# Edge records of a graph network: the first maps of two edge groups are multiplied side by side in TensorE's rows

## The chip, the cores and the metric

The kernel is one program on one core of a Trainium2 chip. The metric is the time of the program on the device, in microseconds. The kernel before took 5859.91 us (median of three runs, 5856.71 to 5860.44).

## The reference, cut to what matters

The reference is a network of eight layers over 3125 nodes and 50000 edges. The change touches one small part of it, the edge filters of the seventh layer, which the kernel computes near its start because they need nothing but the edges' own attributes:

```
def ssp(x):
    return jax.nn.softplus(x) - LOG2
W = ssp(edge_attr @ mlp_w1 + mlp_b1) @ mlp_w2 + mlp_b2     # 50 -> 256 -> 256, for 50000 edges
W = W * C[:, None]
```

`edge_attr` has 50 numbers an edge, and both maps are in float32. The factor C and the use of W come much later in the kernel.

## The kernel before, in words

The function `make_records` computes W (without C) for all edges, joins to each edge's 256 numbers four fields that were sorted earlier (`fld`), and writes the record of 260 numbers to its sorted place in DRAM. It is a stage of its own: a barrier of all engines ends it, and the sum over edges of the first layer follows. The 50000 edges are cut in 391 chunks of 128, four chunks make a group of 512 edges, and there are 98 groups (NGR).

The engines run their own programs and meet by semaphores:

- SP loads the weights and then, group by group, the transposed attributes `attr` (50 partitions by 512 edges) into a ring of three buffers (L400 to L407).
- TensorE's `hidden(g)` (L416) multiplies the attributes by the first weights: two calls, one for each half `c` of the 256 hidden features, each 50 rows by 512 columns. A float32 call is two weight loads and two matmul instructions in the trace, called passes here. The output `ps_h` has two buffers, `g % 2`, of two PSUM banks each. `filters(g)` (L424) multiplies by the second weights: eight calls, 16 passes of 256 columns. The order is hidden(0), hidden(1), a small product for the offsets (L433), and then filters(0), hidden(2), filters(1), hidden(3) and so on.
- ScalarE computes log(1 + exp(-|v|)) of a group in four instructions: Abs of each half (L451), each as soon as its call of `hidden` is done, then Exp (L454) and Ln (L456) over both.
- VectorE adds max(v, 0), read again from `ps_h`, in two instructions (L473), which makes `hs` and frees that buffer of `ps_h`. In its order, `shifted(g + 1)` stands ahead of the two instructions (L485) that add the offset to the filters of group g and write them to `rec`.
- GpSimd sends each chunk's records to DRAM by an indirect DMA (L494), four a group.

What `hidden(g + 2)` waits for is that `hs` of group g is done, since it writes the same buffer of `ps_h`.

Of the kernel before, what the change touches and what calls it, by code (L numbers as in the profile page):

```python
# [17 lines left out]
N, D, E = 3125, 256, 50000  # L18
P = 125
NT = N // P  # L20
G = 4
EC = (E + 127) // 128
NGR = (EC + G - 1) // G
# [14 lines left out]
def stage(k):  # L38

    return Stage(k)  # L40
# [336 lines left out]
def make_records(k, fld, slot_i, attr_t, m_w1, m_b1, m_w2, m_b2, noise):  # L377

    nc = k.nc
    K1, GE = 50, G * 128  # L380
    R = 3
    with stage(k) as s:
        attr = s.sb("attr", [K1, R, GE])
        hid, hs = s.sb("hid", [128, 2, 2, GE]), s.sb("hs", [128, 2, 2, GE])
        minus_b1, floor = s.sb("minus_b1", [128, 2]), s.sb("floor", [128, 2, 128])
        rec = s.sb("rec", [128, R, G, RW])
        w1, b1 = s.sb("w1", [K1, D]), s.sb("b1", [128, 2])
        w2, b2 = s.sb("w2", [128, 2, D]), s.sb("b2", [128, D])
        ps_h, ps_f = s.ps("ps_h", [128, 2, 2, 512]), s.ps("ps_f", [128, 2, G, D])
        w_in, hid_mm, hid_act, hid_exp, hid_ln, hs_done, fil_mm, rec_done = (  # L390
            s.sem(n) for n in ("w_in", "hid_mm", "hid_act", "hid_exp", "hid_ln", "hs_done", "fil_mm", "rec_done"))
        attr_in, sent = ([s.sem(f"{n}{j}") for j in range(R)] for n in ("attr_in", "sent"))
        noise_in, floored, floor_mm, offset = (s.sem(n) for n in ("noise_in", "floored", "floor_mm", "offset"))
        with s.block() as block:
            @block.sync
            def _(sp):
                with nc.allow_non_contiguous_dma(reason="one number a node"):
                    sp.dma_start(k.key[:], noise.rearrange("(t p) -> p t", p=P)).then_inc(noise_in, 16)
                sp.wait_ge(noise_in, 16)
                sp.dma_start(w1[:], m_w1).then_inc(w_in, 16)  # L400
                sp.dma_start(b1[:], m_b1.rearrange("(c p) -> p c", p=128), allow_slow_non_contiguous=True).then_inc(w_in, 16)
                sp.dma_start(w2[:], m_w2.rearrange("(c p) f -> p c f", p=128)).then_inc(w_in, 16)
                sp.dma_start(b2[:], m_b2.partition_broadcast(128)).then_inc(w_in, 16)
                for g in range(NGR):
                    if g >= R:
                        sp.wait_ge(hid_mm, 2 * (g - R) + 2)
                    sp.dma_start(attr[:, g % R, :], attr_t[:, g * GE:(g + 1) * GE]).then_inc(attr_in[g % R], 16)  # L407

            @block.tensor
            def _(pe):  # L410
                def hidden(g):
                    pe.wait_ge(attr_in[g % R], 16 * (g // R + 1))
                    if g >= 2:
                        pe.wait_ge(hs_done, g - 1)
                    for c in range(2):
                        nc.tensor.matmul(ps_h[:, g % 2, c, :], w1[:, c * 128:(c + 1) * 128], attr[:, g % R, :], start=True, stop=True).then_inc(hid_mm, 1)  # L416

                def filters(g):
                    pe.wait_ge(hs_done, g + 1)
                    if g >= 2:  # L420
                        pe.wait_ge(rec_done, 2 * (g - 1))
                    for j in range(G):
                        for c in range(2):
                            ins = nc.tensor.matmul(ps_f[:, g % 2, j, :], hs[:, g % 2, c, j * 128:(j + 1) * 128], w2[:, c, :], start=c == 0, stop=c == 1)  # L424
                        if j % 2:
                            ins.then_inc(fil_mm, 1)

                pe.wait_ge(w_in, 64)
                hidden(0)
                hidden(1)  # L430
                pe.wait_ge(floored, 2)
                for c in range(2):
                    ins = nc.tensor.matmul(ps_f[:, 0, 0, :], floor[:, c, :], w2[:, c, :], start=c == 0, stop=c == 1)  # L433
                ins.then_inc(floor_mm, 1)
                pe.wait_ge(offset, 1)
                for g in range(NGR):
                    filters(g)
                    if g + 2 < NGR:
                        hidden(g + 2)

            @block.scalar
            def _(act):
                nc.scalar.preload_act_table_set("natural_log_exp_and_others")
                act.wait_ge(w_in, 64)
                for g in range(NGR):
                    b = g % 2
                    if g >= 2:
                        act.wait_ge(hs_done, g - 1)
                    for c in range(2):
                        act.wait_ge(hid_mm, 2 * g + c + 1)  # L450
                        ins = nc.scalar.activation(hid[:, b, c, :], ps_h[:, b, c, :], ACT.Abs, bias=b1[:, c:c + 1])  # L451
                    ins.then_inc(hid_act, 1)
                    act.wait_ge(hid_act, g + 1)
                    nc.scalar.activation(hid[:, b, :, :], hid[:, b, :, :], ACT.Exp, scale=-1.0).then_inc(hid_exp, 1)  # L454
                    act.wait_ge(hid_exp, g + 1)
                    nc.scalar.activation(hid[:, b, :, :], hid[:, b, :, :], ACT.Ln, bias=1.0).then_inc(hid_ln, 1)  # L456

            @block.vector
            def _(dve):
                dve.wait_ge(w_in, 64)  # L460
                nc.vector.tensor_scalar(minus_b1[:], b1[:], -1.0, None, ALU.mult).then_inc(floored, 1)
                nc.vector.tensor_scalar(floor[:], b1[:].unsqueeze(2).to_broadcast([128, 2, 128]), -math.log(2.0), None, ALU.add).then_inc(floored, 1)
                dve.wait_ge(floor_mm, 1)
                nc.vector.tensor_tensor(b2[:], ps_f[:, 0, 0, :], b2[:], ALU.add).then_inc(offset, 1)
                dve.wait_ge(floored, 2)
                dve.wait_ge(offset, 1)

                def shifted(g):
                    dve.wait_ge(hid_ln, g + 1)
                    if g >= 2:  # L470
                        dve.wait_ge(fil_mm, 2 * (g - 1))
                    for c in range(2):
                        ins = nc.vector.scalar_tensor_tensor(hs[:, g % 2, c, :], ps_h[:, g % 2, c, :], minus_b1[:, c:c + 1], hid[:, g % 2, c, :], ALU.max, ALU.add)  # L473
                    ins.then_inc(hs_done, 1)

                shifted(0)
                for g in range(NGR):
                    if g + 1 < NGR:
                        shifted(g + 1)
                    if g >= R:  # L480
                        dve.wait_ge(sent[g % R], 16 * G * (g // R))
                    nc.vector.tensor_copy(rec[:, g % R, :, D:RW], fld[:, g * G:(g + 1) * G, :])
                    for h in range(2):
                        dve.wait_ge(fil_mm, 2 * g + h + 1)
                        nc.vector.tensor_tensor(rec[:, g % R, 2 * h:2 * h + 2, 0:D], ps_f[:, g % 2, 2 * h:2 * h + 2, :],  # L485
                                                b2[:].unsqueeze(1).to_broadcast([128, 2, D]), ALU.add).then_inc(rec_done, 1)

            @block.gpsimd
            def _(pool):
                for c in range(EC):  # L490
                    g, j = c // G, c % G
                    pool.wait_ge(rec_done, 2 * g + j // 2 + 1)
                    rows = min(128, E - c * 128)
                    nc.gpsimd.indirect_dma_start(k.rec, bass.IndirectOffsetOnAxis(slot_i[0:rows, c:c + 1], 0), rec[0:rows, g % R, j, :], None).then_inc(sent[g % R], 16)  # L494
                for b in range(R):
                    pool.wait_ge(sent[b], 16 * len([c for c in range(EC) if c // G % R == b]))
# [2862 lines left out]
```

## Time and profile before

| what | value |
|---|---|
| median of the runs | 5859.91 us |
| the profiled execution's own time | 5859.88 us |
| its span, first to last instruction | 5858.1 us |
| mean granted clock of TensorE | 0.819 |
| PE busy | 4159.6 us (71%) |
| DVE busy | 3283.5 us (56%) |
| ACT busy | 2741.5 us (47%) |
| POOL busy | 3079.2 us (53%) |

The times of the trace are counted from the start of the span. PE is TensorE's matmuls and PEld its weight loads, DVE is VectorE, ACT is ScalarE, POOL is GpSimd, SP is SyncE. Busy shares are means over all stages; the stage of the change lies between about 216 and 778 us, so what matters is read from that stretch. In a line of the timeline, "x4" merges four instructions that follow each other, and the time is from the first one's start to the last one's end. A matmul's end is modelled, so its stated duration reaches past the moment at which the next one starts. The granted clock is given in parts of 2.4 GHz: 1.00 is 2.4 GHz and 0.50 is 1.2 GHz.

### The profile page before, as it was taken

How to read it: one execution, taken by the hardware profiler on the slowest of the kernel's cores; microseconds unless marked ns; L12 is line 12 of the kernel's file. 1: busy time of each engine (PE TensorE's matmuls, PEld its weight loads, DVE VectorE, ACT ScalarE, POOL GpSimd, SP SyncE). 2: the span in 40 equal slices, each digit the busy share in tenths (PEclk: the TensorE clock that was granted, in tenths of full speed). 3: DMA queues.
4: the chain of work that ended last, by engine and by line, in shares of the span. 5: the costliest groups of instructions: out<-in, count | busy, mean ns of one | idle time of the engine just before them, and what ended most of it. 6: DMA issues, size and time to landing. Idle time of an engine off the chain costs nothing. (4 is left out here: it accounts for less than half of the span.)

```text
span 5858.1 us, 65580 instructions
## 1 busy us (share of the span) xinstructions
PE 4159.6 (71%) x17366; PEld 2949.1 (50%) x17366; DVE 3283.5 (56%) x7117; ACT 2741.5 (47%) x5926; POOL 3079.2 (53%) x3079
## 2 busy tenths in 40 slices
PE   6799956555947887545557786868886793666766
PEld 3466644445945564212236543755554682333465
DVE  3344446655765666489933587335666215555443
ACT  3466633332325665455424454325664222777533
POOL 3366667771545776145540474426775213777434
PEclk8899977876977877679978798887887796777788
DMA  5333353345644444134340331554443322767357
GB/s 165 116 115 115 115 98 105 105 103 167 207 125 121 109 109 96 44 103 130 118 105 1 71 61 37 183 156 110 112 112 84 114 86 84 214 211 211 82 167 226
DMA packets 426769, 701.50 MB, mean 120 GB/s; under 512 B 150614, under 2 KB 305896, under 8 KB 421850
## 3 DMA queue, kind: packets, MB, share of 16 engines
q0 software_dynamic: 142000, 341.11, 21.2%
q1 hardware_dynamic: 280879, 351.30, 21.0%
q10 hardware_dynamic: 3530, 4.89, 0.3%
q8 instruction: 152, 2.49, 0.2%
q14 instruction: 208, 1.70, 0.1%
HBM read 556.06 MB, written 147.20 MB: 120 GB/s over the span
## 5 line engine op out<-in xcount | busy, mean ns | idle before, releaser
L598 PE MATMUL ps<-msg,same 128*125 128x256 f32 (+2 forms) x3328 | 1264.5, 533 | 616.2 <-DMA msg<-rel_rows,src_rel 231.9
L598 PEld LDWEIGHTS ps<-msg,same 128*125 128x125 f32 x3328 | 763.7, 253 | 1020.7 <-DVE msg L731 270.4
L574 POOL DMA_INDIRECT msg<-d_gat,src_i x832 | 787.0, 946 | 273.1 <-issue 197.1
L494 POOL DMA_INDIRECT rec<-rec,slot_i x391 | 379.2, 970 | 244.1 <-DVE rec L485 154.1
L574 POOL DMA_INDIRECT msg<-d_lin,src_i x416 | 393.4, 946 | 196.2 <-issue 96.0
L574 POOL DMA_INDIRECT msg<-rel_rows,src_rel x416 | 397.8, 956 | 142.8 <-issue 80.7
L670 ACT ACTIVATE off<-ramp_r,minus_lo 128x125 f32<-128x125 f32 x1248 | 390.5, 384 | 2.4 <-PEq L58 2.4
L424 PE MATMUL ps_f<-w,hs 128*128 128x256 f32 x1568 | 366.5, 387 | 2.9 <-DVE hs L473 2.9
L2746 PE MATMUL ps_y<-pr,ident 128*128 128x447 f32 (+1 forms) x448 | 216.4, 610 | 206.1 <-DVE pr L2797 206.1
L1678 ACT ACTIVATE hid<-ps_h,w 128x128 f32<-128x128 f32 x572 | 209.8, 367 | 314.9 <-PE ps_h L1629 288.1
L424 PEld LDWEIGHTS ps_f<-w,hs 128*128 128x128 f32 x1568 | 291.3, 191 | 112.6 <-issue 75.5
L2736 POOL TENSOR_TENSOR dB<-rows,u 128x894 f32<-128x894 f32 (+1 forms) x112 | 215.1, 1922 | 230.9 <-DVE hh L2788 163.1
L654 ACT ACTIVATE far<-ps_b,minus_p 128x512 f32<-128x512 f32 x208 | 142.9, 687 | 380.7 <-PE ps_b L611 380.2
L1629 PE MATMUL ps_h<-xT,w 128*128 128x128 f32 x2288 | 292.7, 281 | 9.1 <-DMA w<-in_L_ffn_packed 7.5
L742 DVE TENSOR_TENSOR x<-x,ps 125x256 f32 x416 | 175.0, 421 | 216.4 <-PE ps L598 190.2
L1629 PEld LDWEIGHTS ps_h<-xT,w 128*128 128x128 f32 x2288 | 284.2, 197 | 20.0 <-DMA w<-in_L_ffn_packed 9.9
L473 DVE SCALAR_TENSOR_TENSOR hs<-ps_h,minus_b,hid 128x512 f32<-128x512 f32 x196 | 138.0, 746 | 278.0 <-ACT hid L456 277.9
L2872 POOL DMA_INDIRECT msg<-d_small,idx x256 | 242.2, 946 | 77.9 <-issue 77.9
L585 PEld LDWEIGHTS ps_v<-vt,pick 125*128 125x128 f32 x1664 | 254.7, 224 | 48.9 <-issue 29.9
L1716 DVE TENSOR_TENSOR y<-ps_o,b 128x256 f32<-128x256 f32 (+1 forms) x202 | 85.7, 424 | 325.4 <-PE ps_o L1654 246.5
L2889 PE MATMUL ps<-spread,oh_lo 128*125 128x500 f32 x512 | 226.2, 596 | 39.5 <-DVE spread L2981 39.5
L2746 PEld LDWEIGHTS ps_y<-pr,ident 128*128 128x128 f32 x448 | 82.8, 205 | 339.3 <-DVE pr L2797 291.6
(602 smaller groups left out, 9276.9 us busy)
## 6 DMA issues: line engine op xcount, KB each, us to landing
w<-in_L_ffn_packed SPq DMA_DIRECT2D x170, 514.0 KB
fil<-rec SPq DMA_DIRECT2D x104, 512.0 KB, 4.2
rows<-bc_d SPq DMA_DIRECT2D x96, 447.0 KB, 3.6
rel_rows<-row SPq DMA_DIRECT2D x25, 896.0 KB
got<-answered SPq DMA_DIRECT2D x30, 560.0 KB
ahead<-in_L_ffn_packed SPq DMA_DIRECT2D x8, 2052.0 KB
lo_rows<-ffn_lo_r SPq DMA_DIRECT2D x32, 500.0 KB
msg<-d_gat,src_i POOLq DMA_INDIRECT x832
```

The lines of the kernel that those rows point to most:

```text
L424: ins = nc.tensor.matmul(ps_f[:, g % 2, j, :], hs[:, g % 2, c, j * 128:(j + 1) * 128], w2[:, c, :], start=c == 0, stop=c == 1)
L494: nc.gpsimd.indirect_dma_start(k.rec, bass.IndirectOffsetOnAxis(slot_i[0:rows, c:c + 1], 0), rec[0:rows, g % R, j, :], None).then_inc(sent ...
L574: nc.gpsimd.indirect_dma_start(msg[:, g % R, j, :], None, table, bass.IndirectOffsetOnAxis(idx[:, n:n + 1], 0)).then_inc(msg_in[g % R], 16)
L585: ins = nc.tensor.matmul(ps_v[:, g % 2, j * H2:(j + 1) * H2], pick[0:P, g % 2, j * 128:(j + 1) * 128], vt[:, ds(t, 1), :].rearrange("p t h ...
L598: nc.tensor.matmul(ps[:, j, 0:width], same[:, g % 2, j, :], msg[:, g % R, j, 0:width], start=True, stop=True).then_inc(mm, 1)
L670: ins = nc.scalar.activation(off[:, b, j, :], k.ramp_r1[:], ACT.Abs, bias=k.minus_lo1[:, n:n + 1])
L1629: ins = nc.tensor.matmul(ps_h[:, at % 4, 0:BR], part(n, c * x.f + f * 128, 128), xT[:, n % 2, c, :], start=c == 0, stop=c == 1)
L1678: nc.scalar.activation(hid[:, n % 2, f, :], ps_h[:, at % 4, 0:BR], x.func, bias=part(n, x.at_b1 + f, 1)).then_inc(h_sb, 1)
L2736: nc.gpsimd.tensor_tensor(dB[:, n % 3, :, 0:hi - lo], both(rows[:, n % R, 0, 0:hi - lo], hi - lo), u[:, :, lo:hi], ALU.mult).then_inc(ins_ ...
L2746: ins = nc.tensor.matmul(ps_y[:, h, 0:size(n)], k.ident[:], pr[:, n % 2, h, 0:size(n)], start=st == 0, stop=st == SN - 1)
L2872: nc.gpsimd.indirect_dma_start(msg[:, g % R, j, :], None, table, bass.IndirectOffsetOnAxis(idx[:, n:n + 1], 0)).then_inc(msg_in[g % R], 16)
L2889: nc.tensor.matmul(ps[:, 0:NT * W], oh_lo[:, g % 2, j, :], spread[:, g % 2, j, :], start=False, stop=False).then_inc(mm, 1)
```

## The change

Two groups now form a pair. The attributes of the even group lie on partitions 0 to 49 and those of the odd group on partitions 64 to 113 of one buffer, of which there are two (before: three buffers of one group). The first weights are loaded twice, to the same partitions. `hidden` now takes a pair: four calls, for each half `c` one from the lower rows (tile position (0, 0)) and one from the upper rows (tile position (64, 0)), each to its own bank of `ps_h`. TensorE waits for both groups' attributes and, since the pair writes both buffers of `ps_h`, for `hs` of both groups of the pair before. Its order becomes hidden(pair 0), the offsets, filters(0), hidden(pair 1), filters(1), filters(2), hidden(pair 2), filters(3), filters(4) and so on. ScalarE starts a group when all four calls of its pair are done. The core of the diff:

```
-        attr = s.sb("attr", [K1, R, GE])
+        attr = s.sb("attr", [UPPER + K1, RA, GE])        # UPPER = 64, RA = 2
...
-                sp.dma_start(w1[:], m_w1).then_inc(w_in, 16)
+                sp.dma_start(w1[0:K1, :], m_w1).then_inc(w_in, 16)
+                sp.dma_start(w1[UPPER:UPPER + K1, :], m_w1).then_inc(w_in, 16)
...
                 for g in range(NGR):
-                    if g >= R:
-                        sp.wait_ge(hid_mm, 2 * (g - R) + 2)
-                    sp.dma_start(attr[:, g % R, :], attr_t[:, g * GE:(g + 1) * GE]).then_inc(attr_in[g % R], 16)
+                    pair, lane = g // 2, g % 2 * UPPER
+                    if pair >= RA:
+                        sp.wait_ge(hid_mm, 4 * (pair - RA) + 4)
+                    sp.dma_start(attr[lane:lane + K1, pair % RA, :], attr_t[:, g * GE:(g + 1) * GE]).then_inc(attr_in[g % (2 * RA)], 16)
...
-                def hidden(g):
-                    pe.wait_ge(attr_in[g % R], 16 * (g // R + 1))
-                    if g >= 2:
-                        pe.wait_ge(hs_done, g - 1)
+                def hidden(pair):
+                    for g in (2 * pair, 2 * pair + 1):
+                        pe.wait_ge(attr_in[g % (2 * RA)], 16 * (pair // RA + 1))
+                    if pair:
+                        pe.wait_ge(hs_done, 2 * pair)
                     for c in range(2):
-                        nc.tensor.matmul(ps_h[:, g % 2, c, :], w1[:, c * 128:(c + 1) * 128], attr[:, g % R, :], start=True, stop=True).then_inc(hid_mm, 1)
+                        for b in range(2):
+                            lane = b * UPPER
+                            nc.tensor.matmul(ps_h[:, b, c, :], w1[lane:lane + K1, c * 128:(c + 1) * 128], attr[lane:lane + K1, pair % RA, :], start=True, stop=True,
+                                             tile_position=(lane, 0)).then_inc(hid_mm, 1)
...
                 for g in range(NGR):
                     filters(g)
-                    if g + 2 < NGR:
-                        hidden(g + 2)
+                    if g % 2 == 0 and g + 2 < NGR:
+                        hidden(g // 2 + 1)
...
+                    act.wait_ge(hid_mm, 4 * (g // 2) + 4)
                     for c in range(2):
-                        act.wait_ge(hid_mm, 2 * g + c + 1)
                         ins = nc.scalar.activation(hid[:, b, c, :], ps_h[:, b, c, :], ACT.Abs, bias=b1[:, c:c + 1])
```

## Rows read from the trace of the kernel before

**Rows 1.** Windows: length, PE PEld DVE ACT POOL busy (instructions), granted clock, DMA share, GB/s.
```profile
216.00:230.00 14.00, 11.11 (x17) 5.29 (x18) 3.51 (x8) 6.84 (x8) 0.00 (x0) 0.50 0.06 20
230.00:777.00 547.00, 541.28 (x1949) 353.91 (x1947) 260.09 (x485) 334.85 (x384) 378.43 (x391) 1.00 0.33 113
...
500.53:511.65 11.12, 11.12 (x41) 7.25 (x40) 5.36 (x11) 6.98 (x8) 7.76 (x9) 1.00 0.33 115
```

**Rows 2.** Waits of the stretch 230 to 777: total us, times, longest.
```profile
DVE hs L473 <- ACT hid L456: 277.9, 96, 4.1
ACT hid L451 <- PE ps_h L416: 188.4, 96, 8.0
```

**Rows 3.** Timeline of one period: start, us, engine, line, operation, [idle before <-releaser].
```profile
502.44 3.72 PE L424 MATMUL ps_f<-w,hs 128*128 128x256 f32 x16
...
504.79 0.97 POOL L494 DMA_INDIRECT rec<-rec,slot_i  x1 [0.30 <-issue]
...
506.09 1.98 PE L416 MATMUL ps_h<-attr,w 50*128 50x512 f32 x4
...
506.84 1.28 DVE L485 TENSOR_TENSOR rec<-ps_f,b 128x512 f32<-128x512 f32 x2
...
507.31 1.49 ACT L451 ACTIVATE hid<-ps_h,b 128x512 f32<-128x512 f32 x2 [1.90 <-PE ps_h L416]
...
508.83 1.06 ACT L454 ACTIVATE hid<-hid 128x1024 f32<-128x1024 f32 x1
...
509.92 1.06 ACT L456 ACTIVATE hid<-hid 128x1024 f32<-128x1024 f32 x1
...
511.01 1.41 DVE L473 SCALAR_TENSOR_TENSOR hs<-ps_h,minus_b,hid 128x512 f32<-128x512 f32 x2 [2.88 <-ACT hid L456]
```

**Rows 4.** The timeline again, in windows narrow enough to show single passes.
```profile
505.78 0.38 PE L424 MATMUL ps_f<-w,hs 128*128 128x256 f32 x1
506.09 0.69 PE L416 MATMUL ps_h<-attr,w 50*128 50x512 f32 x1
...
506.62 0.59 PE L416 MATMUL ps_h<-attr,w 50*128 50x512 f32 x1
...
507.48 0.59 PE L416 MATMUL ps_h<-attr,w 50*128 50x512 f32 x1
...
508.00 0.48 PE L424 MATMUL ps_f<-w,hs 128*128 128x256 f32 x1
...
508.11 0.69 ACT L451 ACTIVATE hid<-ps_h,b 128x512 f32<-128x512 f32 x1
```

**Rows 5.** Timeline of the stage's end.
```profile
756.37 1.98 PE L416 MATMUL ps_h<-attr,w 50*128 50x512 f32 x4
...
766.84 1.41 DVE L473 SCALAR_TENSOR_TENSOR hs<-ps_h,minus_b,hid 128x512 f32<-128x512 f32 x2 [2.88 <-ACT hid L456]
...
768.31 3.32 PEld L424 LDWEIGHTS ps_f<-w,hs 128*128 128x128 f32 x16 [1.15 <-DVE hs L473]
...
776.85 0.93 POOL L494 DMA_INDIRECT rec<-rec,slot_i  x1 [0.30 <-issue]
```

**Rows 6.** Timeline of the stage's start.
```profile
212.41 0.46 SPq L403 DMA_DIRECT2D b<-in_L_gnn_mlp_b  x1
...
216.78 7.16 PE L416 MATMUL ps_h<-attr,w 50*128 50x512 f32 x8 [34.76 <-DMA attr<-in_attr]
...
222.89 1.06 PE L416 MATMUL ps_h<-attr,w 50*128 50x512 f32 x1
...
233.57 1.98 PE L416 MATMUL ps_h<-attr,w 50*128 50x512 f32 x4
```

**Rows 7.** Windows of two later stages.
```profile
2660.00:2680.00 20.00, 10.82 (x25) 4.10 (x25) 19.21 (x20) 10.71 (x26) 11.57 (x7) 1.00 0.43 137
1820.00:1840.00 20.00, 16.22 (x65) 11.12 (x65) 13.56 (x34) 12.38 (x28) 15.12 (x16) 0.83 0.40 108
```

**Rows 8.** Timeline in the first of these stages.
```profile
2665.58 1.77 PE L2746 MATMUL ps_y<-pr,ident 128*128 128x447 f32 x4 [1.53 <-DVE pr L2797]
```

More of the change, by code:

```diff
@@ L379, in make_records @@
     nc = k.nc
-    K1, GE = 50, G * 128
-    R = 3
+    K1, GE, UPPER = 50, G * 128, 64
+    R, RA = 3, 2
     with stage(k) as s:
-        attr = s.sb("attr", [K1, R, GE])
+        attr = s.sb("attr", [UPPER + K1, RA, GE])
         hid, hs = s.sb("hid", [128, 2, 2, GE]), s.sb("hs", [128, 2, 2, GE])
@@ L386, in make_records @@
         rec = s.sb("rec", [128, R, G, RW])
-        w1, b1 = s.sb("w1", [K1, D]), s.sb("b1", [128, 2])
+        w1, b1 = s.sb("w1", [UPPER + K1, D]), s.sb("b1", [128, 2])
         w2, b2 = s.sb("w2", [128, 2, D]), s.sb("b2", [128, D])
@@ L391, in make_records @@
             s.sem(n) for n in ("w_in", "hid_mm", "hid_act", "hid_exp", "hid_ln", "hs_done", "fil_mm", "rec_done"))
-        attr_in, sent = ([s.sem(f"{n}{j}") for j in range(R)] for n in ("attr_in", "sent"))
+        attr_in, sent = [s.sem(f"attr_in{j}") for j in range(2 * RA)], [s.sem(f"sent{j}") for j in range(R)]
         noise_in, floored, floor_mm, offset = (s.sem(n) for n in ("noise_in", "floored", "floor_mm", "offset"))
@@ L426, in filters @@
                             ins.then_inc(fil_mm, 1)
-                pe.wait_ge(w_in, 64)
+                pe.wait_ge(w_in, 80)
                 hidden(0)
-                hidden(1)
                 pe.wait_ge(floored, 2)
@@ L443, in _ @@
                 nc.scalar.preload_act_table_set("natural_log_exp_and_others")
-                act.wait_ge(w_in, 64)
+                act.wait_ge(w_in, 80)
                 for g in range(NGR):
@@ L459, in _ @@
             def _(dve):
-                dve.wait_ge(w_in, 64)
+                dve.wait_ge(w_in, 80)
                 nc.vector.tensor_scalar(minus_b1[:], b1[:], -1.0, None, ALU.mult).then_inc(floored, 1)
```

## The prediction

> **What bounds the kernel now.** I read the windows of the stage first. Between 230 and 777 us TensorE is busy 541 of 547 us at a granted clock of 1.00, GpSimd 378 and the rest less; in a stretch of exactly two groups, 500.53 to 511.65, TensorE is busy all 11.12 us [rows 1]. The reader is to see there that TensorE sets this stage's pace, 11.12 us a pair of groups. The waits say the same from the other side: VectorE waits for ScalarE, ScalarE waits for `ps_h` from TensorE [rows 2], and no attribute load is waited for once the loop runs. The timeline of one period gives the order: 16 filter passes from 502.44, four passes of the first map from 506.09, the next filters from 508.00 [rows 3, 4].
>
> The narrow windows show what a pass costs. Passes of the first map start 0.43 us apart (506.62 to 507.48 is two of them). At each change between 128-row and 50-row work some 0.2 us go: the last filter pass starts at 505.78 and would be through after 0.216 (it is one of 16 that take 3.65 together with such a change), yet the first weight load of `hidden` starts at 506.09, 0.09 later; and the first pass is stated 0.10 longer than its followers (0.69 against 0.59), the time of its exposed weight load [rows 3, 4]. So a group is 16 x 0.216 + 4 x 0.43 + 2 x 0.20 = 5.57 us, and two are 11.14, which the trace confirms with 11.12.
>
> GpSimd is the next bound: four scatters a group at 0.97 + 0.30 us are 5.08, 10.16 a pair [rows 3].
>
> **What the change removes.** Per pair, the first maps' eight passes become eight passes of which some can run side by side, and one block of them instead of two saves a pair of changes, 0.4 us. If TensorE stayed the only bound, this alone would save 1.7 us a pair or more, until GpSimd's 10.16 took over.
>
> **What it adds.** The double buffer of `ps_h` is gone as a double buffer. `hidden` of the next pair writes both halves, so it waits for `hs` of both groups, and ScalarE starts only when all eight passes are through. This makes one chain around the loop. I go round it, with h the start of `hidden`'s first weight load and A the start of the first Abs.
>
> 1. h to A. Before, four passes one after the other take from 506.09 to the Abs of the second half at 508.11, 2.02 us [rows 4]. After, it is 2.02 plus 0.43 for each further step.
> 2. How many steps. No instruction in the trace of before uses the upper rows while the lower are at work, so the price is bounded from both sides: four steps if lower and upper always run together (the two passes of one call use the same rows and start 0.43 apart, so no fewer), eight if never. The order of the code is lower, lower, upper, upper, for each half c. With passes started in order, the second lower pass can go with the first upper one, the second upper one with the first lower one of the next half, and so on: 1, 2+3, 4+5, 6+7, 8. That is five steps. I take five, and h to A is 2.45 us (2.02 with four, 3.74 with eight).
> 3. A to `hs` of the even group. From the second Abs at 508.11 to the end of `hs` at 511.01 + 1.41 is 4.31 us; the other Abs now stands in front of it with 0.59 to 0.69 (between its stated duration and 0.1 less, as neighbours overlap) [rows 3, 4]: 4.90 to 5.00.
> 4. `hs` to TensorE: 0.06 (from 766.84 + 1.41 to 768.31) [rows 5].
> 5. The even group's filters, up to the next `hidden`: 3.65 us (502.44 to 506.09) [rows 3].
>
> The sum is 2.45 + 4.95 + 0.06 + 3.65 = 11.11 us, between 11.06 and 11.16, against 11.12 now. The step next in line is `hs` of the odd group: ScalarE needs some 3.5 us more for it (two Abs 1.3, Exp 1.1, Ln 1.06), so it ends at A + 8.4 and `hidden` could start at A + 8.5, just ahead of A + 8.66 from the filters; its cover is 0.15 us and no more. The odd group's filters cost nothing: they start right behind `hidden`, end at about A + 3.5, and TensorE then stands still for 1.5 us until `hs` of the even group. VectorE's two additions (1.28 us [rows 3]) for the odd group before fit between the two `hs`. GpSimd gets its groups at A + 6 and A + 9.5, and its 10.16 us leave it idle for 1 us a pair.
>
> So the gain on TensorE is real, but is spent on waiting: the work of ScalarE and VectorE on a first group, which ran beside TensorE's, now lies on the chain.
>
> **Start and end of the stage.** One more weight load is issued, and the second group's attributes are needed before the first pass; at 0.46 us an issue [rows 6] TensorE starts 0.8 later. The first passes run at the granted clock of 0.50 [rows 1], 0.87 apart (216.78 to 222.89 is seven) [rows 6]; five steps for eight give back 2.6, but ScalarE, which started after two passes, now starts after eight. By the steps above the second pair's `hidden` starts at about 232.9 instead of 233.57 [rows 6]. At the end GpSimd's last scatter started 20.5 us after the last pair's `hidden` (756.37 to 776.85 [rows 5]); by the chain it would be about 21.5. Together within 1.5 us of nothing. The attribute loads have a whole pair of lead, as they had, and nothing waits for them.
>
> **The sum.** 47 periods at -0.01 us and the ends at some +0.3 are -0.2 us; the period's own uncertainty of 0.05 is 2.4 us. On the profiled execution's 5859.88 us (its span of 5858.1 and 1.8 around it), which is the median of the runs to 0.03, this gives 5860 us.
>
> **The rivals.**
>
> *Always together.* Four steps: the period is 10.68, and 47 x 0.43 = 20 us are gained, 5840 us. For it: separate rows and separate banks of `ps_h`. Against it: the order of the code puts the two passes of one call next to each other, and every line's passes start in order in the timeline. The Trainium skill (TensorEngine Tiling (Array Packing), Overview) gives up to 2x for a contraction of at most 64; no run here shows it, and with it this case is what the kernel would do. Chance 0.08.
>
> *The weight loads of the upper rows wait in line.* If a weight load isn't started before the pass ahead of it in the order has started, each of the three joint steps begins 0.1 us late (the exposed weight load of [rows 4]), and the period is 11.41: 47 x 0.30 = +14, 5874 us. It is slower than before, and decides from 0.25 us a pair on, where 47 of them reach the 11.7 us named below. For it: in the trace a weight load starts only as the pass ahead of it starts. Against it: there both use the same rows, so this says little. The Trainium skill (TensorE: Matmul & The Clock Gate, Part 3: Packing small matmuls) says that weight loads for other rows are pulled ahead and that matmuls start and end in program order, which would be five steps without this delay; by the second half of that rule, four are out of reach. Chance 0.20.
>
> *Not side by side at all.* Eight steps: the period is 12.40, 47 x 1.29 = +61, 5921 us. This is the rival that the change doesn't do what it says: for it, float32 passes at a row position have no row in this trace; against it, nothing that the two share is named by the diff but the columns. Chance 0.15.
>
> *The clock falls.* TensorE would stand still 1.5 us in each 11, ahead of 2.4 us of 50-row passes. In the first stage of [rows 7] it keeps a granted clock of 1.00 with gaps of 1.53 between bursts of 1.77 us [rows 8]; in the second it is busy 16.2 of 20 us and gets 0.83, a mix of its two levels. And in the start of this stage 50-row passes filled 7 us without a rise from 0.50 [rows 1, 6]. If only `hidden` ran at 1.2 GHz, five passes at 0.87 instead of 0.43 would cost 2.2 us a pair, 103 us; if a third of the time, as 0.83 means, 35. So 5895 to 5963 us. Chance 0.08.
>
> **Chances and range.** The forecast keeps 0.49. This kernel's measurement can tell 0.2%, 11.7 us, from no change. Faster: the first rival and a little of the forecast's tail, 0.10. Same: the forecast and a small part of the second rival, 0.47. Slower: the rest, 0.43. The range runs from 5845 to 5925: it takes in the forecast with its ends, the waiting weight loads and eight steps, and leaves out four steps (5840), the fallen clock beyond 5925 and little else. Should the forecast's own mechanism hold, the time lies within 5853 and 5868.
>
> **What would show it.** In the timeline after, passes of the odd groups (upper rows) that start together with one of the even group, five starts 0.43 us apart a pair; with three more delays of 0.1 it is the second rival, with eight it is the third. Filters of odd groups that start right behind `hidden` and a gap of some 1.5 us on TensorE ahead of the even group's filters, put down to DVE `hs`. ScalarE idle for some 4 us once a pair, no longer once a group. Windows at a granted clock of 1.00. Two `hidden` 11.1 us apart. A period clearly under 10.9 would make the chain wrong: then a link of it runs beside another that I put behind it.

## The result, and the profile after

The kernel after takes 5841.73 us (median of ten runs, 5837.98 to 5844.46) against 5860.8 for the kernel before beside it (ten runs): a ratio of 0.9966, 95% interval 0.9957 to 0.9976. That is 19 us faster. The forecast was 5860, no change, in a range from 5845 to 5925; the time lies below it, at the 5840 of the first rival (*always together*, chance 0.08).

The profiled execution has a span of 5840.1 us. The timeline of one period shows what became of [rows 3] and [rows 4] (columns as there; the last fields tell the idle time before and what ended it):

```profile
502.84 3.72 PE L430 MATMUL ps_f<-w,hs 128*128 128x256 f32 x16 [1.42 <-DVE hs L478]
...
504.71 1.41 DVE L478 SCALAR_TENSOR_TENSOR hs<-ps_h,minus_b,hid 128x512 f32<-128x512 f32 x2 [0.66 <-ACT hid L461]
...
506.49 0.30 PEld L421 LDWEIGHTS ps_h<-attr,w 50*128 50x128 f32 x4 [0.33 <-issue]
506.49 1.99 PE L421 MATMUL ps_h<-attr,w 50*128 50x512 f32 x8
507.03 0.19 PEld L421 LDWEIGHTS ps_h<-attr,w 50*128 50x128 f32 x2 [0.24 <-issue]
...
508.41 3.72 PE L430 MATMUL ps_f<-w,hs 128*128 128x256 f32 x16
...
508.61 1.27 ACT L456 ACTIVATE hid<-ps_h,b 128x512 f32<-128x512 f32 x2 [3.93 <-PE ps_h L421]
...
509.91 1.06 ACT L459 ACTIVATE hid<-hid 128x1024 f32<-128x1024 f32 x1
...
511.00 1.06 ACT L461 ACTIVATE hid<-hid 128x1024 f32<-128x1024 f32 x1
...
512.09 1.41 DVE L478 SCALAR_TENSOR_TENSOR hs<-ps_h,minus_b,hid 128x512 f32<-128x512 f32 x2 [4.70 <-ACT hid L461]
...
513.55 3.72 PE L430 MATMUL ps_f<-w,hs 128*128 128x256 f32 x16 [1.42 <-DVE hs L478]
...
517.20 1.99 PE L421 MATMUL ps_h<-attr,w 50*128 50x512 f32 x8
```

The reader is to see, first, that eight passes of the first map now take 1.99 us, as four did in [rows 3]; second, that TensorE stands still for 1.42 us a pair ahead of the even group's filters, until `hs`; third, that from one `hidden` to the next it is 517.20 - 506.49 = 10.71 us, where two groups took 11.12 [rows 1]. In narrow windows the passes show in pairs, four starts for eight:

```profile
506.49 0.70 PE L421 MATMUL ps_h<-attr,w 50*128 50x512 f32 x2
...
507.02 0.60 PE L421 MATMUL ps_h<-attr,w 50*128 50x512 f32 x2
...
507.45 0.60 PE L421 MATMUL ps_h<-attr,w 50*128 50x512 f32 x2
...
507.88 0.60 PE L421 MATMUL ps_h<-attr,w 50*128 50x512 f32 x2
```

In the windows (columns as in [rows 1]) TensorE is idle for 14% of the time, and its granted clock is still 1.00:

```profile
500.00:600.00 100.00, 85.78 (x371) 61.02 (x370) 50.46 (x95) 63.38 (x77) 72.22 (x75) 1.00 0.35 119
```

The second pair's `hidden` starts at 228.00 and the last one's at 731.42, 47 periods of 10.71; before, 233.57 to 756.37, 47 of 11.12 [rows 5, 6]. Together the 47 periods take 503.42 us instead of 522.80. These 19.4 us account for the result.

### The profile page after: what moved, and what is told of

Same layout as the page of the kernel before. It is cut to its first block and busy times, and to the rows that moved or that the text cites. A ratio compares the mean times of both kernels' runs of the same rounds, so it can differ in the third digit from the quotient of the medians.

```text
span 5840.1 us, 65533 instructions
## 1 busy us (share of the span) xinstructions
PE 4068.7 (70%) x17366; PEld 2925.4 (50%) x17366; DVE 3286.4 (56%) x7117; ACT 2727.6 (47%) x5926; POOL 3078.4 (53%) x3079
## 3 DMA queue, kind: packets, MB, share of 16 engines
q10 hardware_dynamic: 3530, 4.89, 0.2%
## 5 line engine op out<-in xcount | busy, mean ns | idle before, releaser
L1709 DVE COPY xT<-ps_t 128x256 f32<-128x256 f32 (+1 forms) x186 | 83.0, 446 | 305.2 <-PE ps_t L1620 303.4
```

## The experiments

Each run is compared with the kernel before on its own chip; medians of the kernel before were 5870.3 for the first four, 5866.7 for the next three and 5865.4 for the last, so ratios are given, and runs of different chips are compared by ratios or by their traces. The stage's length is counted in the trace from the first pass to the last scatter's start: 560.1 us before and 539.4 after. The period is the time between the second and the last pair's `hidden`, over 47.

**The passes' order.** The four calls of a pair in another order, lower rows first:

```
-                    for c in range(2):
-                        for b in range(2):
+                    for b in range(2):
+                        for c in range(2):
```

> The kernel after, with the four calls of a pair in another order: both of the lower rows first, then both of the upper rows. Theory 1 (each half of the rows takes its passes in its own order, whatever stands ahead in the program): four steps of 0.43 us as in the kernel after, a period of 10.71 us a pair, 5842 us. Theory 2 (passes start in the order of the program, and only neighbouring calls are interleaved): the lower rows' four passes run first and only the fourth can go with an upper one, seven steps, a period of 10.71 + 3 x 0.43 = 12.0, 61 us more, 5902 us.

Measured: 5846.26 us, ratio 0.9964 (0.9951 to 0.9978), a period of 10.75 (the first Abs starts 2.16 us behind `hidden`; 2.12 in the kernel after). In windows of its timeline:

```profile
501.47 1.99 PE L421 MATMUL ps_h<-attr,w 50*128 50x512 f32 x8
...
501.47 0.71 PE L421 MATMUL ps_h<-attr,w 50*128 50x512 f32 x2
...
502.00 0.60 PE L421 MATMUL ps_h<-attr,w 50*128 50x512 f32 x2
```

Two passes still start together at 501.47 and at 502.00, though in the program all four passes of the lower rows stand ahead of the first upper one. Theory 1: the upper rows' passes don't wait for lower ones that stand ahead of them. The records name no rows, so that the two of one start are a lower and an upper one is inferred here, from the next run, in which passes on the same rows never start together.

**The same rows.** Pairs, order and waits of the kernel after, but all calls on the lower rows:

```
-        attr = s.sb("attr", [UPPER + K1, RA, GE])
+        attr = s.sb("attr", [K1, RA, 2, GE])
...
-                            nc.tensor.matmul(ps_h[:, b, c, :], w1[lane:lane + K1, c * 128:(c + 1) * 128], attr[lane:lane + K1, pair % RA, :], start=True, stop=True,
-                                             tile_position=(lane, 0)).then_inc(hid_mm, 1)
+                            nc.tensor.matmul(ps_h[:, b, c, :], w1[0:K1, c * 128:(c + 1) * 128], attr[:, pair % RA, b, :], start=True, stop=True).then_inc(hid_mm, 1)
```

> The kernel after with its pairs, its order and its waits, but both groups' attributes on partitions 0 to 49 and all four calls on the lower rows. Theory 1 (the whole gain comes from the passes side by side, and pairing alone costs): eight steps instead of four, 4 x 0.43 = 1.72 us more a pair, a period of 12.43, 81 us more than the kernel after, 5923 us, slower than before by 62. Theory 2 (the gain comes from fewer changes between 128-row and 50-row work, and the first maps' passes are hidden behind other work): within 10 us of the kernel after, 5842 us.

Measured: 5933.69 us, ratio 1.0115 (1.0099 to 1.0130), a period of 12.39. The block of eight passes:

```profile
506.07 3.70 PE L420 MATMUL ps_h<-attr,w 50*128 50x512 f32 x8
```

Theory 1: 3.70 us instead of 1.99. The stage takes 623.1 us: pairing alone costs 63 us, and side by side gives 84 back, of which the periods are 47 x (12.39 - 10.71) = 79.

**ScalarE's start.** The kernel after with a semaphore for each group of the pair, so that the Abs of a half starts when its own call is done:

```
-                    act.wait_ge(hid_mm, 4 * (g // 2) + 4)
                     for c in range(2):
+                        act.wait_ge(hid_mm[b], 2 * (g // 2) + c + 1)
```

> The kernel after, but ScalarE starts the Abs of each half when that half's own call is done (a semaphore for each group of the pair), as the kernel before did, instead of waiting for all four calls. Theory 1 (ScalarE's start lies on the chain around the loop): the first Abs runs beside the last two steps and 0.6 us go from the chain, 10.1 a pair, where GpSimd's eight scatters at 1.275 take over with 10.2: 0.5 x 47 = 24 us less than the kernel after, 5818 us. Theory 2 (TensorE's own passes and their gap set the period): no change, 5842 us.

Measured: 5823.98 us, ratio 0.9922 (0.9908 to 0.9935). The timeline has the first Abs 1.23 us behind `hidden`'s start instead of 2.12, and the gap of 1.42 is 0.74:

```profile
504.20 1.99 PE L422 MATMUL ps_h<-attr,w 50*128 50x512 f32 x8
...
505.43 1.49 ACT L457 ACTIVATE hid<-ps_h,b 128x512 f32<-128x512 f32 x2 [3.04 <-PE ps_h L422]
...
510.59 3.29 PE L431 MATMUL ps_f<-w,hs 128*128 128x256 f32 x14 [0.74 <-DVE hs L479]
```

`hidden` now comes every 10.04 us, faster than GpSimd, which takes 10.23 for its eight scatters and falls behind: its last scatter starts 29 us after the last `hidden` (20.7 in the kernel after), and VectorE waits for scatters to land before it writes the next records (23.6 us in 19 waits between 240 and 700). The stage takes 514.5 us, 25 less than in the kernel after. Theory 1 holds, and this version beats both kernels.

This trace also tells the rows apart, since lower and upper calls now raise a semaphore each. In all 49 blocks the second and the fourth start are one pass that raises the lower rows' semaphore and one that raises the upper rows'. These are the second passes of a lower and an upper call. So the first pass of the upper call, which stands behind both lower ones in the program, has started with the first of them.

**Side by side without pairs.** The kernel before, with its single groups and double buffer, but the two halves of one group's hidden features in lower and upper rows, from attributes that are loaded twice (ScalarE starts a group when both its calls are done):

```
-                    sp.dma_start(attr[:, g % R, :], attr_t[:, g * GE:(g + 1) * GE]).then_inc(attr_in[g % R], 16)
+                    for lane in (0, UPPER):
+                        sp.dma_start(attr[lane:lane + K1, g % R, :], attr_t[:, g * GE:(g + 1) * GE]).then_inc(attr_in[g % R], 16)
...
+                        lane = c * UPPER
+                        nc.tensor.matmul(ps_h[:, g % 2, c, :], w1[lane:lane + K1, c * 128:(c + 1) * 128], attr[lane:lane + K1, g % R, :], start=True, stop=True,
+                                         tile_position=(lane, 0)).then_inc(hid_mm, 1)
```

> The kernel before, with its order, its single groups and its two buffers of ps_h, but the two halves of the hidden features of one group are multiplied side by side: the attributes are loaded twice, to partitions 0 to 49 and 64 to 113, the lower rows make the first half and the upper rows the second. Theory 1 (pairing two groups gives the gain back by making a chain): TensorE needs 16 x 0.216 + 2 x 0.43 + 0.4 = 4.7 us a group, so GpSimd's four scatters (5.1) set the pace; 97 x (5.56 - 5.10) = 45 us less than before, 5816 us. Theory 2 (the doubled attribute loads, 200 KB instead of 100 a group, take the DMA engines' time from the scatters): GpSimd waits for landings, and the time stays above 5835 us.

Measured: 5827.66 us, ratio 0.9930 (0.9917 to 0.9944), 43 us below the kernel before; the stage takes 514.6 us, 45 less. That is theory 1 (45), and not the 5835 or more of theory 2. The waits of the stretch 240 to 700 (total us, times, longest) have a new one:

```profile
DVE rec L486 <- DMA rec<-rec,slot_i: 98.3, 50, 3.4
...
POOL rec L498 <- issue: 90.8, 298, 0.3
```

VectorE waits for scatters to land, while GpSimd issues them with 0.3 us between: GpSimd sets the pace. Its eight scatters take 10.23 us, as in the run of the early start, where attributes are loaded once, and the stages are 0.1 us apart: the doubled loads cost nothing that can be seen. It ends at the same bound as the early start, without pairs.

**The chain's links.** The kernel after once more, and with one more Abs for each even or each odd group:

```
+                    if b == 0:          # b == 1 in the second
+                        ins = nc.scalar.activation(spare[:], ps_h[:, b, 0, :], ACT.Abs, bias=b1[:, 0:1])
                     ins.then_inc(hid_act, 1)
```

> The kernel after, unchanged, on the chip of the next two, as their base: a period of 10.71 us a pair and 0.3 to 0.4% less than the kernel before, both theories alike.

Measured: 5843.89 us, ratio 0.9961 (0.9947 to 0.9975), a period of 10.71.

> The kernel after with one more Abs for each odd group instead. Theory 1 (the odd group's hs ends at 506.12 in the trace after, TensorE would see it at 506.18 and is through with its passes at about 506.4, a slack of 0.2 us): the added 0.6 to 0.65 first fill the slack and then delay the next pair by 0.4, a period of 11.1, 20 us more than the kernel after. Theory 2 (no link of the chain): no change.

Measured: 5858.79 us, ratio 0.9987 (0.9978 to 0.9996), 15 us above the kernel after, a period of 11.03. Now `hidden` waits for the odd group's `hs`, as theory 1 said (it had 0.4 us a period; 0.32 were measured), by 0.28 us in the timeline:

```profile
504.39 1.41 DVE L480 SCALAR_TENSOR_TENSOR hs<-ps_h,minus_b,hid 128x512 f32<-128x512 f32 x2 [1.22 <-ACT hid L463]
...
505.95 1.99 PE L421 MATMUL ps_h<-attr,w 50*128 50x512 f32 x8 [0.28 <-DVE hs L480]
```

> The kernel after with one more Abs for each even group (to a spare tile, not used). Theory 1 (the even group's way through ScalarE and VectorE is a link of the chain, without slack): the back-to-back distance of two Abs, 0.6 to 0.65 us, is added to each period, 11.3 to 11.4, 29 us more than the kernel after (49 x 0.6). Theory 2 (TensorE's passes alone set the period, ScalarE has 35% of idle time to hide it in): no change.

Measured: 5924.67 us, ratio 1.0100 (1.0085 to 1.0116): 81 us, where theory 1 said 29. Both theories miss. The timeline of TensorE tells why:

```profile
491.89 1.99 PE L421 MATMUL ps_h<-attr,w 50*128 50x512 f32 x8
...
499.53 3.72 PE L430 MATMUL ps_f<-w,hs 128*128 128x256 f32 x16 [2.00 <-DVE hs L480]
503.18 1.99 PE L421 MATMUL ps_h<-attr,w 50*128 50x512 f32 x8
...
510.82 5.41 PE L430 MATMUL ps_f<-w,hs 128*128 128x256 f32 x16 [2.00 <-DVE hs L480]
516.15 1.99 PE L421 MATMUL ps_h<-attr,w 50*128 50x512 f32 x8
```

One period is 11.29 us, 0.58 more, close to the 0.6 that was expected. The next is 12.97, since the even group's filters behind the gap of 2.00 us take 5.41 instead of 3.72. In the trace 28 of the 47 periods are of the long kind, which makes the mean of 12.29. The windows put it down to the granted clock, 0.92 where the kernel after had 1.00, a mix of its two levels:

```profile
500.00:600.00 100.00, 84.01 (x329) 59.83 (x328) 45.63 (x86) 59.11 (x74) 64.02 (x66) 0.92 0.31 104
```

That is the fourth rival's mechanism, in a kernel whose gap is 0.58 us longer than the changed one's, and on the filters behind the gap rather than on `hidden`. To test it, the gap was filled with work that is of no use:

```
-                    for j in range(G):
+                    for j in (0, 1, 2, 2, 3) if g % 2 else range(G):
```

> The kernel with one more Abs for each even group, and beside it TensorE multiplies the third chunk of each odd group's filters twice (the same numbers again, four passes of 0.216 us), which lies in the gap ahead of the even group's filters: the gap shrinks from 2.00 to 1.14 us. Theory 1 (the longer Abs adds 0.58 us to every period, and the rest of its cost is the granted clock, which falls behind gaps of 2.00 us and not behind 1.42): the granted clock is 1.00 again, every period is 11.29, 27 us more than the kernel after (47 x 0.58), 54 us less than without the filling, although TensorE does more work. Theory 2 (the clock has nothing to do with the gap): the added passes change nothing or cost, 80 us or more above the kernel after.

Measured: 5873.87 us, ratio 1.0015 (1.0005 to 1.0025), a period of 11.29 throughout, and

```profile
497.75 4.58 PE L430 MATMUL ps_f<-w,hs 128*128 128x256 f32 x20
503.47 3.72 PE L430 MATMUL ps_f<-w,hs 128*128 128x256 f32 x16 [1.14 <-DVE hs L480]
...
500.00:600.00 100.00, 89.77 (x390) 64.86 (x389) 48.24 (x90) 63.47 (x79) 68.56 (x72) 1.00 0.32 111
```

(the last line is of the windows). Against the kernel after that is 0.54% or 32 us more, for 27 expected; against the same kernel without the filling it is some 50 us less, with four more passes a pair. Theory 1.

The gap's length does not tell the whole story. On the same rows the gaps were 1.39 us, and there too the clock fell twice in the stage, each time at the end of the block of eight passes (the last line is of the windows):

```profile
576.73 3.72 PE L428 MATMUL ps_f<-w,hs 128*128 128x256 f32 x16 [1.39 <-DVE hs L476]
580.38 3.84 PE L420 MATMUL ps_h<-attr,w 50*128 50x512 f32 x8
584.15 8.83 PE L428 MATMUL ps_f<-w,hs 128*128 128x256 f32 x32
...
583.82:587.20 3.38, 3.38 (x8) 2.52 (x8) 0.00 (x0) 2.82 (x4) 2.46 (x4) 0.50 0.52 149
```

It fell on the odd group's filters, which have time to spare: the gap behind them closes (32 passes in one row), and the period is 12.52 instead of 12.39.

## Why the prediction was wrong

*The step that failed* is the second of the chain: "With passes started in order, the second lower pass can go with the first upper one, the second upper one with the first lower one of the next half, and so on: 1, 2+3, 4+5, 6+7, 8. That is five steps. I take five". The runs show four: passes start two by two in the kernel after, and also where the program puts all lower ones first. The argument, that every line's passes start in order in the timeline, rested on rows in which all passes share their rows, and so said nothing on the point. The rule of the Trainium skill that was weighed there (TensorE: Matmul & The Clock Gate, Part 3: Packing small matmuls), that matmuls start and end in program order, isn't borne out in this case: with the order lower, lower, lower, lower, upper, the first upper pass starts with the first lower one. That two passes share a start, and in the run on the same rows none do, is seen; that they are a lower and an upper one is read from the semaphores in the run of the early start, and inferred in the others. The Trainium skill (TensorEngine Tiling (Array Packing), Overview) gives up to 2x for a contraction of at most 64, and the trace agrees: eight passes take 1.99 us, as four did before.

*The term.* One step of 0.43 us, 47 times, is 20 us, the difference between 5860 and 5840. The other terms, summed with four steps, gave 10.68. Measured, with the forecast in brackets: from the start of `hidden` to the first Abs 2.12 (506.49 to 508.61; 2.02 with four steps), from there to the end of `hs` of the even group 4.89 (4.95), to TensorE 0.05 (0.06), filters 3.65 (3.65), together 10.71.

*The chain* was right. TensorE's gap of "some 1.5 us" is 1.42, ScalarE's idle time of "some 4 us once a pair" is 3.93. An earlier start of ScalarE takes some 25 us more from the time (514.5 us for the stage instead of 539.4), and a later `hs` adds to it. So pairing gave back most of what side by side brought: of the 1.68 us a period that four steps save against the same rows, 0.41 are left against the kernel before. One sign in the prediction was wrong: "A period clearly under 10.9 would make the chain wrong". The period is 10.71 with every link in its place, and the first rival, with the same chain and four steps, had 10.68.

*The odd group's cover*, 0.15 us by the sum, was some 0.26: one more Abs, which added 0.58 to the period on the even group's way, added 0.32 on the odd group's.

*Start and end* were put at nothing together. From the first pass to the last scatter it is 560.1 us before (216.78 to 776.85 [rows 5, 6]) and 539.4 after (212.74 to 752.13), 20.7 less, of which the periods are 19.4. That the first pass would come 0.8 us later isn't shown: it came 4.0 earlier in this execution, and at 217.32, 0.5 later, in that of the same kernel again. What follows the stage took 6.7 us longer than in the profile of before, and 0.5 to 11.6 us longer in the profiles of the other runs; why is open.

*The other rivals.* The weight loads of the upper rows don't wait in line (their starts too come in twos, as at 507.03), and the eight steps need the same rows. The clock stayed at 1.00 from 230 us to the last filters; with a longer gap in the same loop it didn't.

## What to carry to other kernels

A gain on the engine that bounds a loop is worth only what the next chain leaves: before two buffers are written at once, go round the loop with both on the path, and look for a split (here, two halves of one group) that keeps the double buffer. Passes in different row halves needed no order that interleaves them here. If a change opens a gap on TensorE, read the granted clock of the stretch behind it, not only the gap.

## What the runs showed of the hardware that was not expected

- A pass on the upper rows starts together with one on the lower rows although four passes on lower rows stand ahead of it in the program. How far ahead this reaches wasn't tried.
- In this loop the granted clock stayed at 1.00 with gaps of 1.42 us on TensorE, and with gaps of 2.00 us it did not: behind 28 of 47 of them the next 16 passes took 5.41 us instead of 3.72. With 0.86 us of needless passes in the gap the kernel was 50 us faster. With gaps of 1.39 us, but all passes on the same rows, it fell twice, so what it takes besides the gap is open.
